# Cross-attention: key chunks added on GpSimd, half of the ones products, and a value projection moved between the scores

### Which function is being tuned?

```python
qh = (q @ Wq + bq).reshape(B, LQ, HEADS, D_K).transpose(0, 2, 1, 3)
kh = (k @ Wk + bk).reshape(B, LKV, HEADS, D_K).transpose(0, 2, 1, 3)
vh = (v @ Wv + bv).reshape(B, LKV, HEADS, D_K).transpose(0, 2, 1, 3)
scores = jnp.einsum('bhqd,bhkd->bhqk', qh, kh) * scale
attn = jax.nn.softmax(scores, axis=-1)
out = jnp.einsum('bhqk,bhkd->bhqd', attn, vh)
concat = out.transpose(0, 2, 1, 3).reshape(B, LQ, D_MODEL)
return concat @ Wo + bo
```

### What was edited?

GpSimd adds the two key chunks of the exponentials of a group into a new tile `both`, and the ones products work on that sum: 4 matmuls a group in place of 8, issued one group later than the value products. Each group has a PSUM bank of its own (4 to 7), the input's transposes go to banks 0 and 1, and the transposed maxima go to bank 2. The second chunk of the value projection goes behind the first four scores of the next step, and its copy on ScalarE between the exponentials. The context tile `cx` has one buffer in place of two, and the last group's normalization stands behind the first two maxima and the input's remainders. The reciprocal is written into `o` and multiplied in place. The core of the diff (declarations of semaphores and renamed banks of the readers are left out):

```diff
-        cx = [sb(f"cx{i}", [P, CT, L]) for i in range(2)]
+        cx = sb("cx", [P, CT, L])
...
-        rec = sb("rec", [P, L])
+        both = [sb(f"both{i}", [P, GH, L]) for i in range(2)]
+        bv_rows = both[0][:, :, :].rearrange("p h n -> p (h n)")[:, 0:KT * P].rearrange("p (k n) -> p k n", k=KT)
...
-                after(sp, cx_los, b, back=2)
-                sp.dma_start(cx[par][:, :, :], io["ctxt"][index(b)].rearrange("(k p) t -> p k t", p=P)).then_inc(cx_in[par], 16)
+                after(sp, cx_los, b, back=1)
+                sp.dma_start(cx[:, :, :], io["ctxt"][index(b)].rearrange("(k p) t -> p k t", p=P)).then_inc(cx_in[par], 16)
...
             def transpose_x(b, par):
                 landed(pe, xr_in, b, par)
                 for j in range(2):
 
-                    after(pe, vs, b, back=1)
+                    after(pe, exps, b, back=2)
+                    after(pe, q_los, b, back=1)
                     for k in (2 * j, 2 * j + 1):
                         for c in range(NC):
-                            last = pe.transpose(bank[6 + j][:, (k % 2) * L + c * P:(k % 2) * L + (c + 1) * P],
+                            last = pe.transpose(bank[j][:, (k % 2) * L + c * P:(k % 2) * L + (c + 1) * P],
                                                 xr[par][:, c, k * P:(k + 1) * P], ident[:, :])
                     last.then_inc(xt_mm.sem, 1)
 
             def project_keys(b, j):
                 after(pe, cx_los, b)
-                after(pe, outs, b, GROUPS - 1 + j, 2)
+                after(pe, outs, b, j + 1, 2)
...
             def project_values(b, c):
-                after(pe, xt_los, b)
+                after(pe, cx_los, b)
+                after(pe, outs, b, c + 3, 2)
+                after(pe, vs, b, back=1)
...
-            def weigh(b, par, g):
+            def weigh(b, par, g, newest):
 
                 after(pe, exps, b, GH * (g + 1))
-                after(pe, vs, b)
+                after(pe, vs, newest)
                 if g >= 2:
-                    after(pe, outs, b, g - 1)
+                    after(pe, outs, b, g + 1, 1)
                 else:
                     after(pe, y_s, b, 4, 1)
-                for left, lhs in ((0, v[par]), (L, None)):
-                    for c in range(NC):
-                        for j in range(GH):
-                            h = GH * g + j
-                            last = pe.matmul(bank[4 + g % 2][j * DH:(j + 1) * DH, left:left + L],
-                                             ones[:, :] if lhs is None else lhs[:, c, h * DH:(h + 1) * DH],
-                                             pt[:, h % SLOTS, c * L:(c + 1) * L], start=c == 0, stop=c == NC - 1)
+                for c in range(NC):
+                    for j in range(GH):
+                        h = GH * g + j
+                        last = pe.matmul(bank[4 + g][j * DH:(j + 1) * DH, 0:L], v[par][:, c, h * DH:(h + 1) * DH],
+                                         pt[:, h % SLOTS, c * L:(c + 1) * L], start=c == 0, stop=c == NC - 1)
+                last.then_inc(av_mm.sem, 1)
+
+            def weight_sums(b, g):
+                after(pe, boths, b, g + 1)
+                for j in range(GH):
+                    last = pe.matmul(bank[4 + g][j * DH:(j + 1) * DH, L:2 * L], ones[:, :], both[g % 2][:, j, :], start=True, stop=True)
                 last.then_inc(pv_mm.sem, 1)
 
-            def transpose_max(b, newest):
+            def transpose_max(b):
                 after(pe, maxes, b)
-                after(pe, q_los, newest)
                 for c in range(NC):
-                    last = pe.transpose(bank[0][0:H2, c * P:(c + 1) * P], mx[:, c, :], ident[:, :])
+                    last = pe.transpose(bank[2][0:H2, c * P:(c + 1) * P], mx[:, c, :], ident[:, :])
                 last.then_inc(mt_mm.sem, 1)
 
             def project_out(b, c, newest, ahead=0):
...
-            def step(b, par, ahead):
+            def step(b, par, ahead, behind):
                 nb, np_, mb_ = plus(b, 1), 1 - par, plus(b, 2)
                 for h in range(GH):
                     scores(b, par, h, ahead)
+                if behind and ahead:
+                    project_values(nb, 1)
                 for g in range(1, GROUPS):
                     for j in range(GH):
                         scores(b, par, g * GH + j, ahead)
-                    weigh(b, par, g - 1)
-                weigh(b, par, GROUPS - 1)
+                    weigh(b, par, g - 1, nb if ahead and g > 2 else b)
+                    if g > 1:
+                        weight_sums(b, g - 2)
+                weigh(b, par, GROUPS - 1, nb if ahead else b)
+                weight_sums(b, GROUPS - 2)
 
                 def maxes_of(first):
                     if ahead:
...
                 for j in range(2):
                     if ahead > 1:
                         project_keys(mb_, j)
+                    if j == 0:
+                        weight_sums(b, GROUPS - 1)
                 maxes_of(2)
-                for c in range(NC):
-                    if ahead > 1:
-                        project_values(mb_, c)
-                    maxes_of(4 + 2 * c)
+                if ahead > 1:
+                    project_values(mb_, 0)
+                maxes_of(4)
+                maxes_of(6)
...
             def exponent(b, h):
                 after(act, st_mm, b, h + 1)
                 g = h // GH
                 if h % GH == 0:
-                    after(act, pv_mm, b, (g - 1) if g >= 2 else GROUPS + g - 1, 0 if g >= 2 else 1)
+                    after(act, av_mm, b, (g - 1) if g >= 2 else GROUPS + g - 1, 0 if g >= 2 else 1)
+                    after(act, boths, b, (g - 1) if g >= 2 else GROUPS + g - 1, 0 if g >= 2 else 1)
                 act.activation(pt[:, h % SLOTS, :], bank[h % GH][:, :], ACT.Exp, scale=SCALE).then_inc(exps.sem, 1)
...
                 for h in range(H2):
                     exponent(b, h)
-                    if h == H2 - GH - 1 and ahead > 1:
+                    if h == GH and behind and ahead:
+                        values(nb, np_, 1)
+                    if h == GH + 1 and ahead > 1:
                         context_high(mb_, par)
-                    if h == H2 - 3:
+                    if h == H2 - 1:
                         out_high(b, 0)
                 out_high(b, 1)
+                if ahead > 1:
+                    x_high(mb_)
                 out_high(b, 2)
                 if ahead > 1:
-                    x_high(mb_)
+                    high(mb_, par, k_mm, 4, bk, k_hi, k_his, kst_in)
                 out_high(b, GROUPS - 1)
                 if ahead > 1:
-                    high(mb_, par, k_mm, 4, bk, k_hi, k_his, kst_in)
-                    for c in range(NC):
-                        values(mb_, par, c)
+                    values(mb_, par, 0)
                     high(mb_, par, q_mm, 0, bq, q_hi, q_his, qst_in)
                 if ahead:
                     max_high(nb)
...
             def normalize(b, g):
-                bk_ = bank[4 + g % 2]
+                bk_ = bank[4 + g]
                 after(dve, pv_mm, b, g + 1)
                 after(dve, outs, b, g)
-                dve.reciprocal(rec[:, :], bk_[:, L:2 * L]).then_inc(recs.sem, 1)
+                after(dve, o_los, b, g + 1, 1)
+                dve.reciprocal(o[:, g, :], bk_[:, L:2 * L]).then_inc(recs.sem, 1)
                 after(dve, recs, b, g + 1)
-                after(dve, o_los, b, g + 1, 1)
-                dve.tensor_tensor(o[:, g, :], bk_[:, 0:L], rec[:, :], ALU.mult).then_inc(outs.sem, 1)
+                dve.tensor_tensor(o[:, g, :], bk_[:, 0:L], o[:, g, :], ALU.mult).then_inc(outs.sem, 1)
...
-                for g in range(GROUPS):
+                for g in range(GROUPS - 1):
                     normalize(b, g)
 
                 def some(hs):
...
                 some(range(0, 2))
                 if ahead > 1:
                     x_low(mb_)
+                normalize(b, GROUPS - 1)
                 some(range(2, 4))
...
+            def both_chunks(b, g):
+                after(pool, exps, b, GH * (g + 1))
+                after(pool, pv_mm, b, (g - 1) if g >= 2 else GROUPS + g - 1, 0 if g >= 2 else 1)
+                first = GH * g % SLOTS
+                chunks = pt[:, first:first + GH, :]
+                pool.tensor_tensor(both[g % 2][:, :, :], chunks[:, :, 0:L], chunks[:, :, L:2 * L], ALU.add).then_inc(boths.sem, 1)
...
+                both_chunks(b, 0)
                 if ahead > 1:
                     context_low(plus(b, 2), par)
+                for g in range(1, GROUPS):
+                    both_chunks(b, g)
                 for g in range(GROUPS):
                     out_low(b, g)
```

More of the change, by code:

```diff
@@ L1161, in cross_layer @@
         bv = sb("bv", [P, KT])
-        bv_rows = sb("bv_rows", [P, KT, P])
         bo = sb("bo", [P, D])
         xr = [sb(f"xr{i}", [P, NC, D]) for i in range(2)]
-        cx = [sb(f"cx{i}", [P, CT, L]) for i in range(2)]
+        cx = sb("cx", [P, CT, L])
```

(40 more changed lines are left out.)

### What does the profiler show before the change?

The page is one execution under the profiler, slowest core; times in us unless marked ns, Lnnn a source line. Parts: engine busy times, 40 slices in busy tenths (PEclk is TensorE's granted clock), DMA queues, the critical chain, the costliest instruction groups (busy, mean ns, idle before and its releaser), DMA issues. The chain is left out here.

```text
span 1927.5 us, 40124 instructions
## 1 busy us (share of the span) xinstructions
PE 1788.4 (93%) x14248; PEld 1489.0 (77%) x14248; DVE 1158.9 (60%) x2059; ACT 698.8 (36%) x1450; POOL 468.6 (24%) x552
## 2 busy tenths in 40 slices
PE   3999999999999997689999999999869999999998
PEld 2778888888888875567787777777558989889896
DVE  5576777777777764367777777777644233333323
ACT  6444445544444431434434434443331111111111
POOL 3234444444444331212312222221200000000000
PEclk8899999999999997889999999999879999999999
DMA  4111121111111110735455444544160110101010
GB/s 137 23 32 46 50 57 41 41 42 42 41 41 55 43 43 12 215 84 139 110 126 125 122 122 123 128 114 116 46 215 23 43 44 22 44 22 44 22 44 22
DMA packets 165801, 137.68 MB, mean 71 GB/s; under 512 B 65136, under 2 KB 135792, under 8 KB 165744
## 3 DMA queue, kind: packets, MB, share of 16 engines
q1 hardware_dynamic: 165744, 136.93, 25.8%
HBM read 57.70 MB, written 28.31 MB: 45 GB/s over the span
## 5 line engine op out<-in xcount | busy, mean ns | idle before, releaser
L92 PE MATMUL f_bank<-f_xt_hi,f_w 128*128 128x256 f32 x1024 | 292.3, 285 | 1.8 <-DVE f_xt_lo L2003 1.8
L94 PE MATMUL f_bank<-f_xt_hi,f_w 128*128 128x256 f32 x1024 | 290.2, 283 | 0.0
L93 PE MATMUL f_bank<-f_xt_lo,f_w 128*128 128x256 f32 x1024 | 288.6, 282 | 0.0
L2013 DVE TENSOR_SCALAR f_hq<-f_bank,f_b 128x256 fp8e4<-128x256 f32 x128 | 61.8, 483 | 253.0 <-ACT f_hq L1969 252.3
L1969 ACT ACTIVATE f_hq<-f_bank,f_b 128x256 fp8e4<-128x256 f32 x128 | 60.5, 473 | 402.6 <-PE f_bank L94 402.6
L92 PEld LDWEIGHTS f_bank<-f_xt_hi,f_w 128*128 128x128 f32 x1024 | 193.9, 189 | 3.9 <-issue 2.1
L93 PEld LDWEIGHTS f_bank<-f_xt_lo,f_w 128*128 128x128 f32 x1024 | 194.6, 190 | 0.4
L94 PEld LDWEIGHTS f_bank<-f_xt_hi,f_w 128*128 128x128 f32 x1024 | 192.6, 188 | 0.0
L1645 DVE TENSOR_REDUCE c_mx<-c_bank 128x2 f32<-128x512 f32 x256 | 164.9, 686 | 36.8 <-PE c_bank L1395 36.8
L1560 ACT ACTIVATE c_pt<-c_bank 128x512 f32<-128x512 f32 x256 | 132.2, 615 | 89.6 <-PE c_bank L1412 89.6
L1660 DVE RECIPROCAL c_rec<-c_bank 128x256 f32<-128x256 f32 x64 | 112.5, 1758 | 53.9 <-PE c_bank L1428 52.3
(11 more groups left out here) (225 smaller groups left out, 4514.7 us busy)
## 6 DMA issues: line engine op xcount, KB each, us to landing
c_kst<-c_k_hi SPq DMA_DIRECT2D x128, 128.0 KB, 2.3
c_qst<-c_q_hi SPq DMA_DIRECT2D x128, 128.0 KB, 3.4
d_xt<-in_xt SPq DMA_DIRECT2D x16, 518.0 KB, 4.5
d_xn<-in_x SPq DMA_DIRECT2D x16, 512.0 KB, 3.6
x_scratch<-d_xn SPq DMA_DIRECT2D x16, 512.0 KB, 2.8
c_xr<-x_scratch SPq DMA_DIRECT2D x16, 512.0 KB, 4.7
c_kst<-c_k_lo SPq DMA_DIRECT2D x64, 128.0 KB, 2.3
c_qst<-c_q_lo SPq DMA_DIRECT2D x64, 128.0 KB, 3.2
```

Source lines behind the costliest of these rows:

```text
L92: pe.matmul(out, lhi, rhi, start=first, stop=False)
L93: pe.matmul(out, lhi, rlo, start=False, stop=False)
L94: return pe.matmul(out, llo, rhi, start=False, stop=last)
L2013: dve.tensor_scalar(hq[:, par, m, :], bank[j % 4][:, L:2 * L], b1[:, m:m + 1], 0.0, ALU.add, ALU.max, saturate=False)\
```

### What were the times without the change?

| what | value |
|---|---|
| time, median of 3 (range) | 1929.85 us (1929.76 to 1930.85) |
| profiled execution: its own time | 1929.35 us |
| profiled execution: span | 1927.5 us |
| TensorE matmul busy, whole span | 1788.4 us (93%) |
| VectorE busy, whole span | 1158.9 us (60%) |
| ScalarE busy, whole span | 698.8 us (36%) |
| GpSimd busy, whole span | 468.6 us (24%) |
| in 36.40 us of the cross stage (from 1036.40): TensorE, VectorE, ScalarE, GpSimd busy | 35.37, 27.21, 15.88, 8.02 us |
| granted TensorE clock in that stretch | 1.00 |

### What was predicted before the run?

TensorE looks full but doesn't simply bound the batch; VectorE fills the middle of three links. Per batch +1.7 + 0.4 - 0.6 = +1.5 us at most, +1.2 likely, over 14 to 15 batches: +17 us, 1947 us (1920 to 1960).

### What happened to the run time?

Slower: a run takes 1.6% more time than it did.

The changed kernel took 1960.55 us (median of 4, 1955.66 to 1964.20) against 1929.8 us before (median of 4): a ratio of 1.0164, 95% interval 1.0151 to 1.0177, so about 31 us slower. The profiled execution took 1961.85 us with a span of 1960.1 us.

A forecast was written before the change was run, and what follows sets the result against it.

The forecast's parts named there:

- The limit of the second link: Third reciprocal to query projection, 11.1 us: VectorE works without a gap, so removing TensorE work there gains nothing.
- The first link grows to 12.7 us: First scores to third reciprocal, from 11.0 us: GpSimd adds some 2.4 us per group; fourth group's exponentials may await second sum.
- the value projection among the scores lengthens this link: First link: 1.4 us of value projection moves in, where the scores wait for the exponentials.
- Waits for maxima add 0.4 us to the second link: Some 0.4 us per batch added where maxima wait, beside the first link's growth.
- The last link loses 0.6 us: Before the next scores: the 0.6 us in which transposed maxima waited for the query remainders goes away, per batch.
- the query link was taken as unchanged: Query projection to next scores, counted as one link of 14.3 us: only the 0.6 us loss was forecast, no growth.
- The discount from 1.5 to 1.2 us per batch: Sum per batch: +1.5 us at most was taken as +1.2 us likely, over 14 to 15 batches.

### Why was the prediction right in direction and too small?

I had forecast 1947 us (1920 to 1960) and slower with a chance of 0.70; the kernel took 1960.55 us. The direction was right, and the time lies just above the range. A batch is read here in four links: from its first score to the third group's reciprocal (the first link), from there to the query projection (the second), from there to the output projection (the query link), and from there to the next first score (the last).

**The main cause** of the 31 us has two parts. First, the row sums come later in each batch, since their products wait for GpSimd's adds of 2.38 us each and stand one group later in TensorE's order: the first link takes 13.11 us where it took 11.05 us. With GpSimd's adds cut to a quarter (the row sums of three heads in four are then left out) and the ones products right behind their value products, it took 10.58 us; with only one of the two, 12.93 or 12.65 us. Second, TensorE now waits up to 1.66 us for VectorE's maxima ahead of the query projection, and in 8 of 13 batches the granted clock then falls to its lower level for part of the query link, which took 8.52 us on the mean in place of 7.67 us. Six useless matmuls in that wait kept the clock at 1.00 and made the kernel 13.4 us faster, 1947.11 us; the value chunk put back into its old place there did the same, 1945.91 us. What remains with the clock at 1.00 is about 18 us over the kernel before: the late sums, less the 0.8 us per batch that the last link gains.

**The limit of the second link: right.** I said that TensorE looks full but that the way from the third reciprocal to the query projection belongs to VectorE, so that removing TensorE's work there shortens nothing. In one batch of each kernel TensorE's busy time in this link fell from 11.00 to 8.91 us; the mean link went from 11.33 only to 11.16 us. I had a batch at 36.4 us and this link at 11.1 us; they were 36.63 and 11.33 us before the change, but the forecast adds differences alone, so this didn't move it.

**The first link grows to 12.7 us: right, 0.4 us short; its reason was half of it.** I had the fourth group's exponentials wait for the second GpSimd sum, and they do, for 1.58 us. GpSimd's add of 1,024 elements takes 2.38 us where I had 2.4 us, from 1.29 us for 512; twice that would be 2.58 us. Of the two copies on ScalarE that I counted as new ahead of these exponentials, that of the context stood ahead of them before too. The main miss is that I took GpSimd's duration for the one limit, and I had no row by row sum for the 12.7 us. With a quarter of the adds the exponentials started 1.0 us earlier and the link was still 12.93 us, because the first ones products stand behind the second group's value products, and VectorE then has its normalizations of 2.2 us one after another. That the value projection among the scores lengthens this link is refuted as long as GpSimd's sums are there: with the projection put back behind the scores, the link took 13.16 us.

**Waits for maxima add 0.4 us to the second link: not so.** That link got 0.17 us shorter; the two errors cancel by luck, since the first two links together grew by 1.89 us and I had 2.1 us.

**The last link loses 0.6 us: right.** It went from 6.58 to 5.81 us, as the transposed maxima don't wait for the query remainders now: that wait was 6.9 us over 400 us, some 0.6 us per batch, and is gone.

**The step that failed is a missing term: the query link was taken as unchanged.** I had everything behind the second link at its old length but for that 0.6 us, and reckoned TensorE's idle time in the second link as free. The query link took 8.52 us in place of 7.67 us on the mean, 0.85 us per batch, through the granted clock; with the clock held up by the extra matmuls it took 7.71 us and the kernel 1947.11 us. That the wait of 1.66 us is enough for the fall in every case isn't so: all 13 batches of the changed kernel have it and the clock fell in 8, and in the kernel with the whole sums and the ones products earlier the same wait stood in every batch of the profile, and the clock stayed at 1.00. What decides stays open. The Trainium skill, "TensorE: Matmul & The Clock Gate", section "HAM oscillation — how this bites in real kernels", tells of a loop in which TensorE waits for a transfer in every round and starts the next round at the lower clock. Here the trace agrees in part: a granted clock of 0.86 over 8.79 us stands behind waits of 0.53 and 1.66 us, but they are for VectorE's maxima, and not every round falls.

**The discount from 1.5 to 1.2 us per batch had no row behind it.** The batch grew by 1.97 us, and by 1.07 us with the clock held up. That the kernel with the extra matmuls then takes just the 1947 us of the forecast is partly luck: the first link grew by 0.4 us more than I had, the second came out 0.6 us and the last 0.2 us shorter, and the discount of 0.3 us without a reason covered most of the difference.

### What carries over to other kernels?

A result that is made cheaper but later can lose: ask when its first reader starts and what stands in series behind that, and undo both the duration and the place in the queue before judging either. Work taken from an engine in a stretch that another engine bounds doesn't shorten the stretch, and on TensorE the wait that it leaves can cost more behind it, through the clock, than the work did (here 0.85 us per batch). Before moving work out of a full-looking stretch, find the stretch's own limit. Cut a steady loop into links by a few starts that repeat, and compare the links' lengths one by one: of the four here two grew and two shrank, and the total alone shows none of it.

### What did the runs show of the hardware?

More work made the kernel faster: 1.4 us of matmuls per batch, read by nobody and put into TensorE's wait for the maxima, saved 13.4 us. The lower of the clock's two levels, 1.2 GHz, shows as 0.50 in the granted clock: in the kernel with GpSimd's adds cut to a quarter (ones products a group late) it was 0.50 from 1091.38 to 1092.73 us, just ahead of a stretch from the query to the output projection of 9.61 us with a mean of 0.77. The 0.86 of such a stretch in the changed kernel is a mean of both levels too.

VectorE's scaling of a 128x512 tile (L1677 before, L1695 after) took 531 ns on the mean before and 1557 ns after, because the second of two in a batch starts 0.07 us behind a GpSimd add:

```profile
1031.53 0.52 DVE L1695 TENSOR_SCALAR c_x<-c_x,c_mv,c_rs 128x512 f32<-128x512 f32 x1
...
1032.81 2.38 POOL L1770 TENSOR_TENSOR c_both<-c_pt 128x1024 f32<-128x1024 f32 x1
1032.88 2.60 DVE L1695 TENSOR_SCALAR c_x<-c_x,c_mv,c_rs 128x512 f32<-128x512 f32 x1 [0.83 <-POOL c_rs L1791]
```

It ended 0.29 us after the add. With the add of a quarter (0.73 us) it took 0.94 us and ended 0.28 us after that. The Trainium skill, "SBUF — State Buffer", section "SBUF: two separate sides", says that these two engines share a pair of ports, which a GpSimd instruction or one of certain VectorE instructions holds for its whole length when it starts first, while the other is blocked. Both ends here agree in kind, with 0.29 and 0.28 us of the 0.52 us that the scaling takes alone left behind the add. It cost nothing in this kernel, as VectorE then waits 2.08 us for TensorE anyway.
